# All projections first, and the row maxima moved from tile to tile: the first attention of a four-layer kernel

## The chip, the core and the metric

The kernel runs as one program on one core of a Trainium2 chip. The time is that of the device, in microseconds (us), and a comparison takes the median over several executions. A profile is one further execution, recorded by the hardware profiler. TensorE (PE) multiplies matrices and writes PSUM, VectorE (DVE) and ScalarE (ACT) read PSUM and write SBUF, GpSimd (POOL) works on SBUF, and SyncE (SP) here only issues DMAs. ACT and POOL issue DMAs too, between their other instructions.

## What is computed

Two sequences of 512 tokens, 256 features each, pass four layers (attention, routed experts, gated linear attention, attention with routed experts), each followed by a layer norm. The change lies in the first attention alone, of 16 heads with 16 features:

```python
q = heads(x @ wq + bq); k = heads(x @ wk + bk); v = heads(x @ wv + bv)
scores = jnp.einsum('bhqd,bhkd->bhqk', q, k) / jnp.sqrt(jnp.float32(hd))
scores = scores + (bias + causal)[None]      # slope of the head times (key - query); causal mask
attn = jax.nn.softmax(scores, axis=-1)
out = jnp.einsum('bhqk,bhkd->bhqd', attn, v)
return out.transpose(0, 2, 1, 3).reshape(B, S, D) @ wo + bo
```

## The kernel before, in words

The first stage handles 8 groups G of 4 heads (4 groups per sequence). Its steps are these.

**Projections.** `project(n)`, n = 0 to 7, is one fp32 product of 128 features of q or k for one sequence (n below 4: sequence 0). Each result becomes three bf16 parts: ACT writes the high part (`proj_high`, L2064), DVE the rest (L2119), ACT the middle part (`proj_mid`, L2069), DVE the third (L2123). `project_v(u)` makes v for 256 tokens, and `copy_v(u)` on DVE adds its bias; PE waits for the first of these copies ahead of projection 7, and for all four (`v_copied`) ahead of the first `scores_t`. In the trace an fp32 matmul has two records, so that one projection is 4 of them.

**Stacks.** SP stores the parts of n in DRAM (`store_parts`, L1756). Six DMAs on SP (`stack_q`, L1765) and six on POOL (`stack_k`, L1831) bring them back as rows of `QK_STACK`, a tile with 112 rows for q and one for k, in which 7 slots times 16 features hold the pieces of a product of higher precision than bf16. The seventh slot holds position, slope, and, in two of its rows, the negated row maximum (a high and a low bf16 part), so that the matrix product subtracts it.

**Pass one.** `fill(k)`, 11 per group, 88 in all, computes scores with the query on the partitions (L1940) and the mask (L1943), in a ring of three PSUM banks; `maxes(k)` on DVE (L2143) takes their row maxima. After the first fill of the next group, `turn_maxima` (L1957) transposes the group's 16 columns of maxima to rows; ACT (`max_high`, L2079) and DVE (`max_low`, L2154) split them in two bf16 parts, `MAX_HL`. SP stores these 8 KB in DRAM (`store_maxima`, L1770) and POOL loads them into the two rows of the q stack (`load_maxima`, L1836).

**Pass two.** In 32 units u = (G, j), `scores_t(G, j, x)` (L1969, L1972) computes the scores again with the key on the partitions, two heads for x = 0 and two for x = 1. Only its first call in a group waits for the group's maxima, and each call waits for the exponential (L2096, on ACT) that last read its banks. `values(G, j)` (L1984) multiplies with v, beside which stands a column of ones, so that the sums of the softmax come out too. `copy_ot(G - 1)` (L2085) copies a finished group out of PSUM, `turn_back` (L1995) transposes it and `normalise` divides. PE works through one list: for each unit, the next unit's two `scores_t`, this unit's `values`, and between them 2 to 5 fills. The first 17 fills (`FIRST_FILLS`) run ahead of all units.

**Other traffic.** After `stack_q(4)` SP issues the loads of `wo`, X (the residual, 1 MB) and the output bias; both of the latter count on the semaphore `x_in`, for which POOL waits before it adds the bias to X (L1854). After that SP loads the weights of the experts, 1.5 MB for each group from the third on (`load_experts`, L1783 and L1784).

Of the kernel before, what the change touches and what calls it, by code (L numbers as in the profile page):

```python
# [14 lines left out]
P = 128  # L15
# [60 lines left out]
def program(nc, io, out):  # L76
    with ExitStack() as ctx:  # L77
# [83 lines left out]
        QK_STACK = [cut(21504 + 8192 * n, 8192, BF16).rearrange("p (h t) -> p h t", h=H) for n in range(2)]  # L161
        STACK_ROWS = [[t[s:ROWS:SLOTS7, :, :] for s in range(SLOTS7)] for t in QK_STACK]
# [6 lines left out]
        max_rows = nc.dram_tensor("max_rows", (GROUPS, 2, 4 * QT, P), BF16, kind="Internal").ap()  # L169
# [106 lines left out]
        MAX_ROWS = slice(SLOTS7 * 4 + BIAS_SLOT, ROWS, SLOTS7 * 8)  # L276
# [38 lines left out]
        for r, use in enumerate(RING):  # L315
            late = use[0] == "maxima" and RING[r + 1][0] == "fill"
            if not late:
                TAKES.append(use)
            if r and RING[r - 1] not in TAKES:
                TAKES.append(RING[r - 1])  # L320
# [6 lines left out]
        def stack_slot(n, w, s):  # L327
# [3 lines left out]
            return (STACK_ROWS[w][s][:, h:h + heads, c * S:(c + 1) * S],  # L331
                    scratch[w, SLOT_PARTS[w][s], HD0 * h:HD0 * (h + heads), c * S:(c + 1) * S]
                    .rearrange("(h d) t -> d h t", d=HD0))

# [1412 lines left out]
        def _(sp):  # L1747
# [19 lines left out]
            def store_maxima(k):  # L1767
                sp.wait_ge(sem("a_taken"), TAKEN["maxima", k])
                wait(sp, sem(f"maxima_stored{k % 2}"), 16 * (k // 2))
                sp.dma_start(max_rows[k].rearrange("a q n -> q a n"), MAX_HL[:, k % 2, :, :])\  # L1770
                    .then_inc(sem(f"maxima_stored{k % 2}"), 16)

# [20 lines left out]
            store_maxima(0)  # L1793
            for n in (4, 5):
                store_parts(n)
            stack_q(3)
            for n in (6, 7):
                store_parts(n)
# [4 lines left out]
            store_maxima(1)  # L1803
            store_maxima(2)
            for w in range(2):
                sp.wait_ge(sem(f"parts_stored{w}"), 64)
            for k in range(3, GROUPS):
                load_experts((k - 3,))
                store_maxima(k)
# [7 lines left out]
        def _(pool):  # L1817
# [3 lines left out]
            def load_bias_rows(c):  # L1821
                for w in range(2):
                    pool.dma_start(STACK_ROWS[w][BIAS_SLOT][:, :, c * S:(c + 1) * S], io["a_bias"][w])\
# [9 lines left out]
            def load_maxima(k):  # L1833
                b, g = k // 4, k % 4
                pool.wait_ge(sem(f"maxima_stored{k % 2}"), 16 * (k // 2 + 1))
                pool.dma_start(QK_STACK[0][MAX_ROWS, 4 * g:4 * g + 4, b * S:(b + 1) * S],  # L1836
                               max_rows[k].rearrange("a (h i) n -> a h (i n)", i=QT))\
# [489 lines left out]
```

## Time and profile before

| | |
|---|---|
| median of 3 runs | 1076.49 us (1075.85 to 1077.66) |
| the profiled execution's own time | 1077.06 us |
| its span | 1075.3 us |
| busy: PE, DVE, ACT, POOL | 978.5, 621.8, 406.7, 318.7 us |
| mean granted TensorE clock | 0.969 |
| first stage of attention | 0 to about 140 us of the span |

The change touches the first stage only. The span runs from the first to the last instruction that the profiler recorded; the profiled execution's own time is 1.8 us longer. Busy time is the time in which an engine executes, the clock is given as a share of 2.4 GHz.

### The profile page before, as it was taken

The page shows a single profiled execution, that of the slowest core. Times are in us where ns is not written, and L with a number is a line of the kernel's source. Part 1 is how long each engine was busy: PE and PEld are TensorE (multiplying, and loading weights), DVE is VectorE, ACT ScalarE, POOL GpSimd, SP SyncE. Part 2 cuts the span into 40 slices and gives each one's busy share as a digit, 9 for nine tenths or more (in the row PEclk, how much of TensorE's full clock was granted, in tenths as well). Part 3 has the DMA queues.
Part 4 walks back from the last instruction along what each step waited for, and adds up shares of the span by engine and source line. Part 5 has one row for each costly group of instructions (what it writes and reads, how often), then busy time and mean ns, then how long its engine had stood idle before and what let it go on. Part 6 is the DMA issues. An engine that isn't in the chain of part 4 may idle for free. (4 is left out here: it accounts for less than half of the span.)

```text
span 1075.3 us, 15651 instructions
## 1 busy us (share of the span) xinstructions
PE 978.5 (91%) x5461; PEld 713.8 (66%) x5462; DVE 621.8 (58%) x1314; ACT 406.7 (38%) x850; POOL 318.7 (30%) x395
## 2 busy tenths in 40 slices
PE   7879889999949998789999999999998799999994
PEld 3434455665623454568888888888887578888883
DVE  3656444222243457777777777877776665454445
ACT  2335642211205322255555555455555232222222
POOL 4420002000050555323343343343421224334320
PEclk8989999999969999999999999999999899999998
DMA  7744453011132000011112111112010214433311
GB/s 216 228 142 155 154 188 108 10 35 49 32 122 79 1 1 18 14 40 40 41 40 79 40 40 41 40 40 71 19 41 1 59 57 137 127 113 104 118 58 40
DMA packets 40962, 78.95 MB, mean 73 GB/s; under 512 B 5944, under 2 KB 25544, under 8 KB 40888
## 3 DMA queue, kind: packets, MB, share of 16 engines
q1 hardware_dynamic: 36120, 68.05, 19.6%
q0 software_dynamic: 3088, 8.33, 2.5%
q10 hardware_dynamic: 1680, 1.61, 0.5%
q8 instruction: 44, 0.72, 0.3%
q14 instruction: 30, 0.25, 0.1%
HBM read 68.66 MB, written 9.31 MB: 73 GB/s over the span
## 5 line engine op out<-in xcount | busy, mean ns | idle before, releaser
L1628 POOL CAST WP_high<-A 128x256 fp32r<-128x256 f32 x128 | 52.9, 413 | 238.2 <-DVE rinv L1414 231.8
L1314 ACT ACTIVATE A<-PS,negmax 128x128 f32<-128x128 f32 (+3 forms) x128 | 67.6, 528 | 130.1 <-DVE negmax L1408 130.1
L1630 POOL TENSOR_TENSOR WP_low<-A,WP_high 128x256 fp32r<-128x256 f32 x128 | 98.7, 771 | 10.2
L1519 ACT ACTIVATE A<-PS 128x512 f32<-128x512 f32 x50 | 29.8, 598 | 143.3 <-PE PS L1559 143.2
L1701 DVE TENSOR_TENSOR A<-PS,A 128x512 f32<-128x512 f32 x44 | 30.4, 691 | 84.6 <-PE PS L1559 80.9
L1559 PE MATMUL PS<-XT_high,W_high 128*128 128x512 f32 x200 | 78.3, 392 | 0.5 <-DVE XT_low L1261 0.5
L1559 PE MATMUL PS<-XT_high,W_low 128*128 128x512 f32 x200 | 78.0, 390 | 0.0
L1559 PE MATMUL PS<-XT_low,W_high 128*128 128x512 f32 x200 | 77.8, 389 | 0.0
L1417 DVE TENSOR_SCALAR A<-A,rinv 128x128 f32<-128x128 f32 (+3 forms) x128 | 74.8, 584 | 4.5
L2143 DVE TENSOR_REDUCE negmax<-PS 128x1 f32<-128x384 f32 (+3 forms) x88 | 53.5, 638 | 34.5 <-PE PS L1943 34.4
L1652 POOL CAST W_high<-A 128x768 fp32r<-128x768 f32 x25 | 29.7, 1188 | 139.0 <-PE PS L1571 126.4
L1175 PE MATMUL PS<-ident,A 128*128 128x128 f32 x320 | 58.8, 282 | 11.5 <-DVE A L1417 11.3
L1400 DVE SCALAR_TENSOR_TENSOR QK_low<-PS,QK_high 128x512 fp32r<-128x512 f32 x64 | 43.9, 685 | 35.1 <-ACT QK_high L1306 35.1
L1408 DVE TENSOR_REDUCE negmax<-PS 128x1 f32<-128x128 f32 (+3 forms) x128 | 61.3, 479 | 2.1 <-PE PS L1168 2.1
L1422 DVE TENSOR_TENSOR PT_low<-PS,PT_high 128x128 fp32r<-128x128 f32 (+3 forms) x128 | 61.2, 478 | 0.3 <-ACT PT_high L1321 0.3
L1153 PE MATMUL PS<-XTD_high,WP_high 128*128 128x512 f32 x128 | 56.1, 438 | 3.4 <-DVE XTD_low L1261 1.8
L1321 ACT ACTIVATE PT_high<-PS 128x128 fp32r<-128x128 f32 (+3 forms) x128 | 55.0, 430 | 7.5 <-PE PS L1175 7.5
L1306 ACT ACTIVATE QK_high<-PS 128x512 fp32r<-128x512 f32 x64 | 38.2, 597 | 43.1 <-PE PS L1153 42.9
L476 PE MATMUL PS<-A 128*128 x120 | 54.3, 595 | 0.0
L650 DVE TENSOR_TENSOR A<-A,PS 128x512 f32<-128x512 f32 x23 | 15.8, 687 | 64.4 <-PE PS L476 64.4
L2096 ACT ACTIVATE A<-PS 128x1024 f32<-128x1024 f32 (+3 forms) x64 | 43.2, 701 | 25.3 <-PE PS L1972 24.7
L1414 DVE RECIPROCAL rinv<-rowsum 128x1 f32<-128x1 f32 x128 | 21.0, 164 | 52.1 <-ACT A L1314 47.8
(282 smaller groups left out, 2615.2 us busy)
## 6 DMA issues: line engine op xcount, KB each, us to landing
A<-in_w_qkv SPq DMA_DIRECT2D x16, 768.0 KB, 4.5
A<-in_w_chunks SPq DMA_DIRECT2D x25, 384.0 KB, 3.3
A<-in_L_w_gate_up SPq DMA_DIRECT2D x8, 1024.0 KB, 5.2
A<-in_L_w_down SPq DMA_DIRECT2D x8, 512.0 KB, 6.1
A<-in_w_o SPq DMA_DIRECT2D x16, 256.0 KB, 2.7
A<-cw_rows SPq DMA_DIRECT2D x8, 512.0 KB, 3.9
qk_parts<-A SPq DMA_DIRECT2D x8, 384.0 KB, 3.1
A<-qk_parts SPq DMA_DIRECT2D x18, 128.0 KB, 3.5
```

The lines of the kernel that those rows point to most:

```text
L476: ins = nc.tensor.matmul(PS[:, 2 * g + p, :], XT[:, k, n * P:(n + 1) * P] if shared else XIT[:, p, k, :], A[:, bass.ds(at + (k * 2 + g) * ...
L1153: ins = nc.tensor.matmul(PS[:, bank, :], WP[m % 2][w][:, w_at:w_at + P], XTD_HL[x][:, k, b * S:(b + 1) * S], start=k == 0 and x + w == 0, ...
L1175: ins = nc.tensor.transpose(PS[:, 2 + N % 2, j * P:(j + 1) * P], PB1[:, N % 4, j * P:(j + 1) * P], ident[:, :])
L1314: nc.scalar.activation(PB1[:, N % 4, 0:w], PS[:, N % 2, 0:w], ACT.Exp, bias=negmax[:, N % 8:N % 8 + 1], accum_out=rowsum[:, N % 8:N % 8 + ...
L1321: nc.scalar.activation(pt_block(PT_HL[0], N), turned(N), ACT.Copy).then_inc(sem("d_pt_high"), 1)
L1408: nc.vector.tensor_reduce(negmax[:, N % 8:N % 8 + 1], PS[:, N % 2, 0:(N % QT + 1) * P], AX_X, ALU.max, negate=True).then_inc(sem("d_max"), 1)
L1417: nc.vector.tensor_scalar(PB1[:, N % 4, 0:w], PB1[:, N % 4, 0:w], rinv[:, N % 8:N % 8 + 1], None, ALU.mult).then_inc(sem("d_norm"), 1)
L1422: nc.vector.tensor_tensor(pt_block(PT_HL[1], N), turned(N), pt_block(PT_HL[0], N).bitcast(F32), ALU.subtract).then_inc(sem("d_pt_low"), 1)
L1559: ins = nc.tensor.matmul(PS[:, 2 * g + u % 2, :], W_HL[c % 4][w][:, at:at + P], XT_HL[x][:, k, b * S:(b + 1) * S], start=k == 0 and x + w ...
L1628: nc.gpsimd.tensor_copy(WP[m % 2][0][:, half], raw).then_inc(sem("d_w_high"), 1)
L1630: nc.gpsimd.tensor_tensor(WP[m % 2][1][:, half], raw, WP[m % 2][0][:, half].bitcast(F32), ALU.subtract)\
L2143: nc.vector.tensor_reduce(negmax0[:, b, at:at + (n - 1) * QT + 1:QT], PS[:, ring_bank(use), 0:n * w].rearrange("p (h k) -> p h k", h=n), AX_X,
```

## The change

Four edits go together.

1. **Projections.** `project(4)` to `project(7)` move ahead of `fill(0)`. `project_v(2)` and `project_v(3)` follow fills 11 and 13 instead of 15 and 16. ACT and DVE interleave their four passes over neighbouring projections, and SP stores parts 4 to 7 in one run.
2. **Maxima.** The DRAM tensor `max_rows` goes. `move_maxima(eng, k)` issues two DMAs from `MAX_HL` straight into the two rows of the q stack, each of 16 times 128 bf16 values (4 KB). Groups 0 and 1 are issued by ACT, groups 2 to 7 by POOL, all of them behind POOL's addition to X; before, POOL had loaded group 2 ahead of it. `max_low(0)` follows `maxes(11)` directly. The stack is laid out as (sequence, head, token) instead of (head, both sequences' tokens), so that four heads of one row are 4 KB in one piece.
3. **Copy.** `copy_ot(G - 1)` stands behind both exponentials of the unit (G, 0), instead of between them.
4. **Expert loads.** Those of slot k - 3 wait until the maxima of group k are split. Before, they were issued as soon as the store of group k - 1 had been.

The diff (lines that only follow from the new layout or repeat a pattern are left out):

```diff
-        QK_STACK = [cut(21504 + 8192 * n, 8192, BF16).rearrange("p (h t) -> p h t", h=H) for n in range(2)]
-        STACK_ROWS = [[t[s:ROWS:SLOTS7, :, :] for s in range(SLOTS7)] for t in QK_STACK]
+        QK_STACK = [cut(21504 + 8192 * n, 8192, BF16).rearrange("p (c h t) -> p c h t", c=B, h=H) for n in range(2)]
+        STACK_ROWS = [[t[s:ROWS:SLOTS7, :, :, :] for s in range(SLOTS7)] for t in QK_STACK]
...
-        max_rows = nc.dram_tensor("max_rows", (GROUPS, 2, 4 * QT, P), BF16, kind="Internal").ap()
...
-        MAX_ROWS = slice(SLOTS7 * 4 + BIAS_SLOT, ROWS, SLOTS7 * 8)
+        MAX_ROWS = [SLOTS7 * d + BIAS_SLOT for d in (4, 12)]
...
+            late = use[0] == "maxima" and RING[r + 1][0] == "fill" and use[1] > 0
...
-            return (STACK_ROWS[w][s][:, h:h + heads, c * S:(c + 1) * S],
+            return (STACK_ROWS[w][s][:, c, h:h + heads, :],
...
+        def moved(k):
+
+            return (f"max_rows_first{k}", 32) if k < 2 else (f"max_rows_in{k % 2}", 32 * (k // 2))
+
+        def move_maxima(eng, k):
+
+            b, g = k // 4, k % 4
+            eng.wait_ge(sem("a_taken"), TAKEN["maxima", k])
+            for a, row in enumerate(MAX_ROWS):
+                eng.dma_start(QK_STACK[0][row:row + 1, b, 4 * g:4 * g + 4, :].rearrange("p h t -> p (h t)"),
+                              MAX_HL[:, k % 2, a, :]).then_inc(sem(moved(k)[0]), 16)
...
-            def store_maxima(k):
-                sp.wait_ge(sem("a_taken"), TAKEN["maxima", k])
-                wait(sp, sem(f"maxima_stored{k % 2}"), 16 * (k // 2))
-                sp.dma_start(max_rows[k].rearrange("a q n -> q a n"), MAX_HL[:, k % 2, :, :])\
-                    .then_inc(sem(f"maxima_stored{k % 2}"), 16)
...
-            store_maxima(0)
-            for n in (4, 5):
+            for n in range(4, 8):
                 store_parts(n)
             stack_q(3)
-            for n in (6, 7):
-                store_parts(n)
...
-            store_maxima(1)
-            store_maxima(2)
...
             for k in range(3, GROUPS):
+                sp.wait_ge(sem("a_taken"), TAKEN["maxima", k])
                 load_experts((k - 3,))
-                store_maxima(k)
...
-                    pool.dma_start(STACK_ROWS[w][BIAS_SLOT][:, :, c * S:(c + 1) * S], io["a_bias"][w])\
+                    pool.dma_start(STACK_ROWS[w][BIAS_SLOT][:, c, :, :], io["a_bias"][w])\
...
-            def load_maxima(k):
-                b, g = k // 4, k % 4
-                pool.wait_ge(sem(f"maxima_stored{k % 2}"), 16 * (k // 2 + 1))
-                pool.dma_start(QK_STACK[0][MAX_ROWS, 4 * g:4 * g + 4, b * S:(b + 1) * S],
-                               max_rows[k].rearrange("a (h i) n -> a h (i n)", i=QT))\
-                    .then_inc(sem(f"max_rows_in{k % 2}"), 16)
...
-            load_maxima(0)
...
-            load_maxima(1)
-            load_maxima(2)
...
-            for k in range(3, GROUPS):
-                load_maxima(k)
+            for k in range(2, GROUPS):
+                move_maxima(pool, k)
...
-                    pe.wait_ge(sem(f"max_rows_in{G % 2}"), 16 * (G // 2 + 1))
+                    pe.wait_ge(sem(moved(G)[0]), moved(G)[1])
...
+            for n in range(4, 8):
+                project(n)
             pe.wait_ge(sem("consts_in"), 64)
             for k in range(FIRST_FILLS):
                 fill(k)
-                if k >= N_FILLS and k < N_FILLS + 4:
-                    project(4 + k - N_FILLS)
-                if k in (15, 16):
-                    project_v(k - 13)
+                if k in (11, 13):
+                    project_v(k // 2 - 3)
...
-            for n in range(4):
+            for n in range(2):
                 proj_high(n)
                 proj_mid(n)
+            for n in range(2, 8):
+                proj_high(n)
+                if n % 4 == 3:
+                    proj_mid(n - 1)
+                    proj_mid(n)
+                elif n > 4:
+                    proj_mid(n - 1)
...
-                wait(act, sem(f"maxima_stored{k % 2}"), 16 * (k // 2))
+                if k >= 2:
+                    act.wait_ge(sem(moved(k - 2)[0]), moved(k - 2)[1])
...
             max_high(0)
-            for n in range(4, 8):
-                proj_high(n)
-                proj_mid(n)
+            move_maxima(act, 0)
...
-                    if (j, x) == (0, 0) and G > 0:
+                    if u == 2 and x == 0:
+                        move_maxima(act, 1)
+                    if (j, x) == (0, 1) and G > 0:
                         copy_ot(G - 1)
...
-            def proj_parts(n):
+            def proj_rest(n):
                 c, j, w = PROJ[n]
+                wait(dve, sem("a_parts"), n - 1)
...
+            def proj_third(n):
...
-                if k % N_FILLS == 1 and k > N_FILLS:
+                if k == N_FILLS:
+                    max_low(0)
+                if k % N_FILLS == 1 and k > 2 * N_FILLS:
...
-            for n in range(4):
-                proj_parts(n)
+            for n in range(2):
+                proj_rest(n)
+                proj_third(n)
+            for n in (2, 3):
+                proj_rest(n)
+            for n in (2, 3):
+                proj_third(n)
             copy_v(0)
             copy_v(1)
+            proj_rest(4)
+            for n in range(5, 8):
+                proj_rest(n)
+                if n < 7:
+                    proj_third(n - 1)
             for k in range(FIRST_FILLS):
                 maxes(k)
-                if k >= N_FILLS and k < N_FILLS + 4:
-                    proj_parts(4 + k - N_FILLS)
-                if k in (15, 16):
-                    copy_v(k - 13)
+                if k < 2:
+                    proj_third(6 + k)
+                if k in (11, 13):
+                    copy_v(k // 2 - 3)
```

ACT around the first maxima. L2079 (after: L2077) is `max_high`, L2064 and L2069 (after: L2054, L2059) are the high and middle parts of the projections, L2096 (after: L2092) is the exponential. Before (three more such pairs and the first exponentials follow):

```order
L2064 ACTIVATE A<-PS,bqk 128x512 [waits proj_done]
L2069 ACTIVATE A<-A 128x512 [waits a_proj_rest]
L2079 ACTIVATE A<-PS 16x128 [waits a_filled]
L2064 ACTIVATE A<-PS,bqk 128x512 [waits proj_done]
L2069 ACTIVATE A<-A 128x512 [waits a_proj_rest]
```

After, where L343 is a DMA of `move_maxima`:

```order
L2054 ACTIVATE A<-PS,bqk 128x512 [waits proj_done]
L2059 ACTIVATE A<-A 128x512 [waits a_proj_rest] x2
L2077 ACTIVATE A<-PS 16x128 [waits a_filled]
L343 DMA A<-A 1x16x128 [waits a_taken]
L343 DMA A<-A 1x16x128
L2092 ACTIVATE A<-PS 128x1024 [waits a_scores_t] x2
L2092 ACTIVATE A<-PS 128x2x384 [waits a_scores_t] x2
L2077 ACTIVATE A<-PS 16x128 [waits a_filled]
L2092 ACTIVATE A<-PS 128x2x256 [waits a_values,a_scores_t]
L343 DMA A<-A 1x16x128 [waits a_taken]
L343 DMA A<-A 1x16x128
L2092 ACTIVATE A<-PS 128x2x256 [waits a_values,a_scores_t]
```

The four projections' passes moved ahead of `max_high(0)`, the two DMAs of group 0 follow it, and those of group 1 stand between the two exponentials of unit (0, 2).

POOL from the last bias rows on. L1831 is `stack_k`, L1836 `load_maxima`, L1854 (after: L1844) the addition to X. Before:

```order
L1823 DMA A<-in_a_bias 16x16x512 x2
L1836 DMA A<-max_rows 2x4x512 [waits maxima_stored0]
L1831 DMA A<-qk_parts 16x8x512 [waits stacked_k1,parts_stored1]
L1831 DMA A<-qk_parts 16x8x512 x5
L1831 DMA A<-qk_parts 16x8x512 [waits stacked_k0,parts_stored1]
L1831 DMA A<-qk_parts 16x8x512 x5
L1836 DMA A<-max_rows 2x4x512 [waits maxima_stored1]
L1836 DMA A<-max_rows 2x4x512 [waits maxima_stored0]
L1854 ISA
L1854 TENSOR_TENSOR X<-X,biasrow 128x2048 [waits x_in]
```

After:

```order
L1823 DMA A<-in_a_bias 16x8192 x2
L1831 DMA A<-qk_parts 16x8x512 [waits stacked_k1,parts_stored1]
L1831 DMA A<-qk_parts 16x8x512 x5
L1831 DMA A<-qk_parts 16x8x512 [waits stacked_k0,parts_stored1]
L1831 DMA A<-qk_parts 16x8x512 x5
L1844 ISA
L1844 TENSOR_TENSOR X<-X,biasrow 128x2048 [waits x_in]
L343 DMA A<-A 1x16x128 [waits a_taken]
L343 DMA A<-A 1x16x128
```

The three loads of maxima ahead of the addition are gone, and group 2's two DMAs stand behind it.

PE from the values' projections to the first fills. L1897 (after: L1887) is a projection of q or k, L1913 (after: L1903) one of v, L1940 (after: L1930) a fill. Before:

```order
L1913 MATMUL PS<-A,XT 128x256 [waits w_v0]
L1913 MATMUL PS<-A,XT 128x256 x3
L1913 MATMUL PS<-A,XT 128x256 [waits a_proj_rest]
L1913 MATMUL PS<-A,XT 128x256 x3
L1940 MATMUL PS<-A 128x128 [waits stacked_k0,bias_rows_in0,stacked_q0,consts_in]
L1940 MATMUL PS<-A 128x128 x3
```

After:

```order
L1903 MATMUL PS<-A,XT 128x256 [waits w_v0]
L1903 MATMUL PS<-A,XT 128x256 x3
L1903 MATMUL PS<-A,XT 128x256 [waits a_proj_rest]
L1903 MATMUL PS<-A,XT 128x256 x3
L1887 MATMUL PS<-XT,A 128x512 [waits a_proj_rest,xT_in1]
L1887 MATMUL PS<-XT,A 128x512 x5
L1887 MATMUL PS<-XT,A 128x512 [waits v_copied]
L1887 MATMUL PS<-XT,A 128x512
L1930 MATMUL PS<-A 128x128 [waits stacked_k0,bias_rows_in0,stacked_q0,consts_in]
```

The projections 4 to 7, eight matmuls, stand ahead of the fill that waits for the stacks.

## Rows read from the trace of the kernel before

**Rows 1.** Timeline of PE, 0 to 66 us: start, duration, engine, idle before.
```profile
14.01 3.62 PE L1913 MATMUL PS<-A,XT 128*128 128x256 f32 x16
22.11 0.58 PE L1940 MATMUL PS<-A 112*128 112x128 bf16 x4 [4.49 <-DMA A<-qk_parts]
...
29.55 1.94 PE L1897 MATMUL PS<-XT,A 128*128 128x512 f32 x4
...
44.73 0.59 PE L1969 MATMUL PS<-A 112*128 112x512 bf16 x2 [3.14 <-issue]
...
65.57 1.04 PE L1969 MATMUL PS<-A 112*128 112x512 bf16 x2 [7.19 <-DMA A<-max_rows]
```
**Rows 2.** Timeline of DVE, 20 to 60 us.
```profile
23.16 6.82 DVE L2143 TENSOR_REDUCE negmax<-PS 128x4 f32<-128x512 f32 x12 [3.77 <-PE PS L1943]
32.25 0.75 DVE L2119 SCALAR_TENSOR_TENSOR A<-PS,bqk,A 128x512 f32<-128x512 f32 x1 [2.27 <-ACT A L2064]
...
43.89 0.74 DVE L2132 TENSOR_TENSOR A<-PS,biasrow 128x256 f32<-128x256 f32 x2
...
54.66 0.27 DVE L2154 TENSOR_TENSOR A<-PS,A 16x128 bf16<-16x128 f32 x1
```
**Rows 3.** Timelines of ACT's and SP's DMA issues, and of POOL.
```profile
2.30 0.50 ACTq L2051 DMA_DIRECT2D ident<-in_ident  x1
...
53.88 0.78 SPq L1802 DMA_DIRECT2D biasrow<-in_L_attn_bo  x1
...
82.73 0.46 SPq L1784 DMA_DIRECT2D A<-in_L_w_down  x1
...
74.05 4.55 POOL L1854 TENSOR_TENSOR X<-X,biasrow 128x2048 f32<-128x2048 f32 x1
83.69 0.55 POOL L1836 DMA_DIRECT2D A<-max_rows  x1 [5.09 <-DMA max_rows<-A]
```
**Rows 4.** DMA issues in six short stretches: KB each, us to landing.
```profile
A<-qk_parts POOLq DMA_DIRECT2D x6, 128.0 KB, 4.1
...
biasrow<-in_L_attn_bo SPq DMA_DIRECT2D x1, 128.0 KB, 8.8
...
max_rows<-A SPq DMA_DIRECT2D x1, 8.0 KB, 8.2
...
A<-max_rows POOLq DMA_DIRECT2D x1, 8.0 KB, 2.1
...
A<-in_L_w_down SPq DMA_DIRECT2D x1, 512.0 KB, 5.9
...
A<-max_rows POOLq DMA_DIRECT2D x1, 8.0 KB, 5.1
```
**Rows 5.** Four windows: busy PE, PEld, DVE, ACT, POOL; granted clock, DMA share, GB/s.
```profile
29.70:62.60 32.90, 24.35 (x137) 12.38 (x135) 18.93 (x35) 10.66 (x18) 8.71 (x17) 0.92 0.82 238
54.00:61.50 7.50, 4.26 (x42) 2.01 (x41) 5.31 (x10) 1.37 (x4) 0.00 (x0) 0.94 0.99 276
47.50:50.00 2.50, 2.50 (x16) 0.85 (x14) 1.25 (x2) 1.43 (x2) 0.00 (x0) 0.50 0.33 118
65.50:70.50 5.00, 4.93 (x27) 2.42 (x28) 1.38 (x2) 0.98 (x2) 0.00 (x0) 0.50 0.00 0
```
**Rows 6.** Timelines of PE, ACT and DVE, 79 to 127 us.
```profile
79.15 0.60 PE L1969 MATMUL PS<-A 112*128 112x512 bf16 x2
...
83.06 0.50 PE L1969 MATMUL PS<-A 112*128 112x384 bf16 x2 [0.87 <-ACT A L2096]
...
90.08 0.60 PE L1969 MATMUL PS<-A 112*128 112x512 bf16 x2
...
126.80 0.50 PE L1969 MATMUL PS<-A 112*128 112x384 bf16 x2 [0.81 <-ACT A L2096]
...
81.49 0.60 ACT L2085 ACTIVATE A<-PS 128x512 f32<-128x512 f32 x1 [0.57 <-PE PS L1984]
...
80.84 0.27 DVE L2154 TENSOR_TENSOR A<-PS,A 16x128 bf16<-16x128 f32 x1
```

More of the change, by code:

```diff
@@ L315, in program @@
         for r, use in enumerate(RING):
-            late = use[0] == "maxima" and RING[r + 1][0] == "fill"
+            late = use[0] == "maxima" and RING[r + 1][0] == "fill" and use[1] > 0
             if not late:
@@ L1923, in stacked @@
             def stacked(w, b, h, lo, hi):
-                return QK_STACK[w][0:ROWS, h, b * S + lo:b * S + hi]
+                return QK_STACK[w][0:ROWS, b, h, lo:hi]
             def fill(k):
```

## The prediction

> **What bounds the kernel now.** I read the list of waits (longest first), then the timelines of the four engines through the first stage, then the DMA issues and windows. After this stage PE waits for a DMA only in places that the change does not touch, so the question is when the stage ends. PE goes through one fixed list, and three of its waits matter. Ahead of the first fill it stands for 4.49 us until the stacks have landed, ahead of the first scores_t of group 0 for 3.14 us, and ahead of group 1's for 7.19 us, the only wait for maxima in the stage [rows 1]. The reader should see what the last one is made of. Group 1's maxima are split by 54.93 (54.66 + 0.27) [rows 2], their store stands in SP's queue behind X and the bias and takes 8.2 us to land, and the load after it takes 2.1 [rows 4]. A steady group takes 10.93 us (79.15 to 90.08), with one wait of 0.87 us for ACT [rows 6].
>
> I follow three moments of the span: T0, when the first scores_t of group 0 starts (now 44.73), T1 for group 1 (65.57) and T2 for group 2 (79.15) [rows 1, 6].
>
> **T0.** The values' projections end at 17.6, where PE now idles. Four projections go there, 1.8 us each by the start of one and of what follows it (a record of 1.94, of which the next overlaps some) [rows 1]: to 24.7. The stacks have landed by then (22.11), so that wait is covered, and the fills start 2.6 us later than now. DVE needs 1.5 us from the end of a projection to the end of its rest pass (31.49 to 33.00) [rows 1, 2], so its first maxima start at 26.1. Twelve of them take 6.82 us [rows 2], and two third-part passes now stand between them, 0.65 each (an estimate from the 0.75 of the rest pass, which the next instruction overlaps). The transpose, which waits for the eleventh, then runs at 26.1 + 6.2 + 1.3 = 33.6. Behind it PE has two values' projections of 1.8 (half of 3.62) [rows 1] and at most two fills of 0.45: to 38.2. The last copy of v takes 0.74 [rows 2], plus 0.2 of hand-over: 39.1. The moved rows must be there too. The split ends at 34.5, ACT has nothing else to do, and an issue costs it 0.5 [rows 3], so the second DMA goes out at 35.0. Its landing is what no row shows: it lies between 2.1 us (the same 8 KB, quiet engines) and 8.2 (behind X). I take 4.1, the landing of POOL's stack DMAs beside SP's traffic, as the engines are saturated there [rows 4]: 39.1, no wait. **T0 = 39.1, 5.6 earlier.** The four projections' passes cost ACT and DVE nothing more than this; their cover is the projections on PE.
>
> **T1.** From T0 to the wait of group 1 PE takes 13.64 us now (65.57 - 7.19 - 44.73). In it stand 2.5 us at half the clock, after 3.14 us of idleness [rows 1, 5]; without the idle time I take 1.1 off (0 to 1.25). ACT now waits for the split and issues two DMAs between two exponentials; scores_t(0, 3, 1) and values(0, 2) are queued behind that, and I add 0.3 for them (0 to 1.3). So PE is ready at 39.1 + 12.8 = 51.9. The split, 10.2 us after T0 now, ends at 48.2, the second issue starts at 48.7, and with 4.1 us it has landed at 52.8. **T1 = 52.8, 12.8 earlier**; the wait of 7.19 becomes 0.9.
>
> **T2.** From T1 to T2 it takes 13.58 us now, with 4.93 us of PE's work at half the clock after the long wait [rows 1, 5, 6]. At full clock this is 2.5 less: 11.1, so PE is ready at 63.9. But group 2's maxima are now issued by POOL behind its addition to X, 4.55 us [rows 3], which waits for X and the bias, landed at 62.7 now (53.9 + 8.8) [rows 3, 4]. SP issues them earlier, since parts 4 to 7 are ready early, and what sets them is the sum of the bytes: 32.9 us at 238 GB/s are 7.83 MB from 29.7 on, and at the 276 GB/s of a full stretch [rows 5] they take 28.4 us: 58.1. The addition ends at 62.7, the second issue starts 0.6 later, and it lands after 2.1 us, since nothing else is in flight: 65.4. **T2 = 65.4, 13.75 earlier**, with a new wait of 1.5.
>
> **The copy.** In groups 2 to 5 the copy of the sums first waits 0.57 for the values [rows 6], and the second exponential stands behind both. With the copy last, it starts right after the first, and scores_t(G, 1, 1) no longer waits its 0.87; the copy lies beside the next fill. That is 4 x 0.87 = 3.5 [rows 6]. I bound it at 1.15 each, as the second exponential starts 1.15 earlier (0.57 of waiting and the copy of 0.6). In groups 6 and 7, without fills, the wait is 0.81 [rows 6], but values(G, 0) then wants the copy at its old time; I take 0.5 each (0 to 0.81). **4.5 in all.**
>
> **At no cost.** The expert loads start a group later, but the group itself is earlier, and PE has no wait for them in this stage or the next. The bias rows are the same bytes in longer pieces; as the first pair lands with the weights, I give the start of the projections 0.5 us either way. Two issues on POOL instead of one cost 0.6 where POOL idles.
>
> **Sum**, against the profiled execution's 1077.06: 13.75 + 4.5 = 18.25 less is 1058.8. The median of the runs is 0.57 lower: **1058.2**.
>
> **A rule against a row.** POOL's 8 KB, issued a microsecond after SP's expert weights, landed after 5.1 us instead of 2.1 [rows 4], almost with the last byte of those 1.5 MB (83.7 + 5.1 against 82.7 + 5.9) [rows 3]. The Trainium skill (DMA: Bandwidth & Descriptors, Queues, rings and completion order) says that each DMA engine takes turns between the queues, packet by packet. By that a small DMA on ACT's own queue would pass the backlog, and T1 would be ready-bound, near 52; by the row it would land with the backlog. My 4.1 us lies between, and the row's reading is the first rival.
>
> **Rivals.** *First: the moved rows land with all that is queued ahead of them.* For it speaks the row just named. At 35.0 the queued bytes are 7.83 MB less stacks 3 and 4 (24 DMAs of 128 KB) and the loads behind them (1.44 MB), 3.24 MB, which end at 41.4: T0 = 41.5. Group 1's rows end with the bias at 58.1, T1 = 58.2, after 3.9 us of idleness that brings the half clock back; T2 = 58.2 + 11.1 + 1.2 (half of 2.5) = 70.5, 8.7 earlier. With the copy 13.2 less: 1063.3. Against it: the load of group 0 landed in time under heavy traffic.
>
> *Second: X lands by 56.6* (291 GB/s), and POOL is no bound. T2 = 63.9, 1.5 less: 1056.7.
>
> *Third: the clock falls during the fills*, in which PE waits for DVE half of the time for 8 us. The two values' projections then cost 3.6 more, T1 = 56.4, T2 = 67.5: 1060.3. Against it: in the steady groups it holds.
>
> *Fourth, slower than before: the moves of groups 3 to 7 fall behind the expert loads*, which the same semaphore now releases, on SP beside POOL. From the split to the next group's scores_t there are 8.97 us (81.11 to 90.08) [rows 6], 8.1 with the faster copy. The second issue plus 5.1 makes 5.7; if it ends with the weights, 1.6 + 5.9 = 7.5 [rows 3, 4]. Each microsecond above 8.1 is paid five times. It decides from 3.65 us each, a landing 11.8 after the split; at 12.6 the kernel takes 1080.7. No row lands so late.
>
> **Chances.** The forecast 0.55, the first rival 0.20, the second 0.12, the third 0.08, the fourth 0.03, no difference (some early wait that I miss eats all) 0.02. The range goes from all gains at their bounds (T2 = 63.9 and 6.2 for the copy: 1055.0) to the first rival with 3 us for the copy (1065). 0.2%, or 2.2 us, is what a measurement of this kernel tells from no change. Faster 0.95, the same 0.02, slower 0.03.
>
> **What would show it.** First fill near 24.7 with no wait for stacks, PE at full clock from there to T0; T0 near 39; a wait for the moved rows under 1 us at T1, and its landing near 4 us; POOL's addition starting near 58 and a wait of 1 to 2 us for maxima at T2; groups of about 10.1 us with no wait of scores_t for ACT; no wait for maxima after group 2. Most wrong would be a landing of 7 us or more for the moved rows, or X landing far from 58.

## The result, and the profile after

The changed kernel takes 1062.49 us (median of 4 runs, 1061.45 to 1063.59), the kernel before beside it 1076.62 (1075.85 to 1077.66): a ratio of 0.9868 [0.9851, 0.9885], 14.1 us or 1.3% faster. The forecast was 1058.2, with a range of 1055 to 1065. The time is 4.3 us above the forecast and near the 1063.3 of the first rival. The profiled execution took 1063.59 us.

The page of the changed kernel, its span and the busy time of each engine:

```profile
span 1061.8 us, 15645 instructions
...
PE 975.9 (92%) x5461; PEld 714.2 (67%) x5462; DVE 622.1 (59%) x1314; ACT 405.9 (38%) x850; POOL 320.5 (30%) x399
```

PE worked 2.6 us less than before and the span is 13.5 us shorter, so nearly all of it is waiting that went. The timeline of PE (start, duration, line, idle before) shows where, against [rows 1] and [rows 6]:

```profile
17.50 7.03 PE L1887 MATMUL PS<-XT,A 128*128 128x512 f32 x16
24.37 0.39 PE L1930 MATMUL PS<-A 112*128 112x128 bf16 x4
...
26.76 0.34 PE L1930 MATMUL PS<-A 112*128 112x384 bf16 x1 [1.11 <-DVE negmax L2144]
...
33.40 0.28 PE L1947 MATMUL PS<-ident,negmax 128*16 128x128 f32 x1
...
39.17 0.59 PE L1959 MATMUL PS<-A 112*128 112x512 bf16 x2 [0.71 <-DMA A<-A]
...
55.01 1.04 PE L1959 MATMUL PS<-A 112*128 112x512 bf16 x2 [2.94 <-DMA A<-A]
...
68.48 0.60 PE L1959 MATMUL PS<-A 112*128 112x512 bf16 x2
...
78.38 0.60 PE L1959 MATMUL PS<-A 112*128 112x512 bf16 x2
...
111.48 0.50 PE L1959 MATMUL PS<-A 112*128 112x384 bf16 x2 [0.30 <-ACT A L2092]
...
143.93 5.07 PE L457 MATMUL PS<-rw,XT 128*128 128x8 f32 x32 [0.34 <-ACT XT L544]
```

The four projections (17.50) fill the idle time in which PE had waited for the stacks, and the fills start without a wait. T0 is 39.17, T1 55.01 with a wait of 2.94 for the moved rows (`A<-A`), T2 68.48 without a wait; a steady group takes 9.90 us (68.48 to 78.38). The router's matmuls, the first work behind the stage that both kernels have alike, start at 143.93; before, they started at 159.69. The stage ends 15.8 us earlier.

Timelines of ACT, SP, POOL around the moves, to be read beside [rows 3]; the later ones are ACT's copy of the sums:

```profile
34.32 1.49 ACTq L343 DMA_DIRECT2D A<-A  x2
...
48.04 1.15 ACTq L343 DMA_DIRECT2D A<-A  x2
...
29.66 8.56 SPq L1767 DMA_DIRECT2D qk_parts<-A  x4
38.31 7.70 SPq L1776 DMA_DIRECT2D A<-qk_parts  x12
...
46.69 0.48 SPq L1803 DMA_DIRECT2D X<-in_x  x1
47.20 3.92 SPq L1804 DMA_DIRECT2D biasrow<-in_L_attn_bo  x1
...
58.68 4.52 POOL L1844 TENSOR_TENSOR X<-X,biasrow 128x2048 f32<-128x2048 f32 x1 [14.24 <-DMA biasrow<-in_L_attn_bo]
63.15 1.01 POOL L343 DMA_DIRECT2D A<-A  x2
...
69.23 1.94 ACT L2092 ACTIVATE A<-PS 128x1024 f32<-128x1024 f32 x2 [0.28 <-PE PS L1962]
71.05 0.60 ACT L2083 ACTIVATE A<-PS 128x512 f32<-128x512 f32 x1
```

DMA issues in short stretches (KB each, median us to landing), beside [rows 4]: the two of ACT's first pair, each by itself; the last two DMAs of the stacks; X; the bias and ACT's second pair; POOL's pair for group 2; POOL's pair for a later group beside the expert loads.

```profile
A<-A ACTq DMA_DIRECT2D x1, 4.0 KB, 2.9
...
A<-A ACTq DMA_DIRECT2D x1, 4.0 KB, 4.1
...
A<-qk_parts SPq DMA_DIRECT2D x2, 128.0 KB, 8.2
...
X<-in_x SPq DMA_DIRECT2D x1, 1024.0 KB, 10.2
...
biasrow<-in_L_attn_bo SPq DMA_DIRECT2D x1, 128.0 KB, 11.4
A<-A ACTq DMA_DIRECT2D x2, 4.0 KB, 6.4
...
A<-A POOLq DMA_DIRECT2D x2, 4.0 KB, 1.6
...
A<-A POOLq DMA_DIRECT2D x2, 4.0 KB, 4.9
```

The same 4 KB take 1.6 us when nothing else is in flight and 6.4 at 48.6. The last of the stacks, issued near 45.5, has landed by about 54 (45.4 + 8.5), the moved rows land at 55.0, X at 56.9, the bias at 58.6.

Windows (busy PE, PEld, DVE, ACT, POOL; granted clock, DMA share, GB/s), beside [rows 5]:

```profile
30.00:35.00 5.00, 4.84 (x22) 2.69 (x22) 4.29 (x9) 0.27 (x1) 1.22 (x3) 0.66 1.02 313
45.00:50.00 5.00, 3.93 (x37) 2.06 (x36) 4.22 (x9) 1.45 (x4) 0.00 (x0) 1.00 1.08 266
...
52.50:55.00 2.50, 0.00 (x0) 0.00 (x0) 0.94 (x2) 0.00 (x0) 0.00 (x0) 0.77 1.12 315
...
55.00:60.00 5.00, 4.99 (x27) 2.47 (x28) 1.39 (x2) 1.04 (x2) 1.32 (x1) 0.50 0.36 111
...
143.80:154.40 10.60, 10.47 (x42) 7.41 (x42) 5.11 (x30) 3.38 (x4) 0.00 (x0) 0.68 0.58 208
```

The DMA engines are full from 45 to 55, PE stands idle for 2.9 us in the third window, and behind it works at 1.2 GHz for 5 us. So T1 to T2 takes 13.47 us, as before (13.58).

**Where the rest of the gain went.** The stage ends 15.8 us earlier, the span 13.5. The difference lies behind the stage, in code that the change does not touch: from the start of the router's matmuls to the end the kernel before takes 915.6 us (1075.3 - 159.69) and this one 917.9. The last window shows a place. It covers the router's first matmuls up to the same point as the window of the kernel before that follows here, takes 1.6 us more, and has a clock of 0.68 instead of 0.81; the remaining 0.7 us were not traced.

```profile
159.50:168.50 9.00, 8.81 (x41) 6.09 (x42) 4.59 (x30) 3.43 (x5) 0.00 (x0) 0.81 0.70 250
```

Over 13 profiles of kernels that differ only in this stage, that remainder lies anywhere from 913.8 to 920.2 us, and three profiles of the changed kernel itself have 917.6 to 918.1. So one profile prices the code behind the stage only to a few microseconds. How much of this spread is chance, and how much follows from the version ahead of it, is not shown: the stretch of the last window takes 10.4 us in all three profiles of the changed kernel, but also in x_late, proj_only and all_late, 7.1 in copy_between, and 8.8 in the other six, the kernel before among them. The stage itself repeats better, but not to tenths: T0 and T1 of the changed kernel lie up to 1.3 us apart in its three profiles, R in two of them 0.2 apart and in the third 1.3 later.

### The profile page after: what moved, and what is told of

Its sections match the earlier page's. It is cut to its first block and busy times, and to the rows that moved or that the text cites. A ratio compares the mean times of both kernels' runs of the same rounds, so it can differ in the third digit from the quotient of the medians.

```text
span 1061.8 us, 15645 instructions
## 1 busy us (share of the span) xinstructions
PE 975.9 (92%) x5461; PEld 714.2 (67%) x5462; DVE 622.1 (59%) x1314; ACT 405.9 (38%) x850; POOL 320.5 (30%) x399
## 5 line engine op out<-in xcount | busy, mean ns | idle before, releaser
L1530 ACT ACTIVATE A<-PS 128x512 f32<-128x512 f32 x50 | 29.8, 598 | 143.1 <-PE PS L1570 143.1
L1332 ACT ACTIVATE PT_high<-PS 128x128 fp32r<-128x128 f32 (+3 forms) x128 | 55.1, 431 | 7.5 <-PE PS L1186 7.5
L661 DVE TENSOR_TENSOR A<-A,PS 128x512 f32<-128x512 f32 x23 | 15.8, 687 | 64.7 <-PE PS L487 64.7
L2092 ACT ACTIVATE A<-PS 128x1024 f32<-128x1024 f32 (+3 forms) x64 | 42.6, 706 | 25.9 <-PE PS L1962 23.2
```

Source lines behind the costliest of these rows:

```text
L1332: nc.scalar.activation(pt_block(PT_HL[0], N), turned(N), ACT.Copy).then_inc(sem("d_pt_high"), 1)
```

## Experiments

The experiments come in three sets: again to copy_between, proj_only to move2_first, again2 to all_late. Each set ran on one chip, with the kernel before beside it, whose medians were 1080.23, 1078.21 and 1077.78 us. In the second set its 19 executions went from 1073.4 to 1083.1, so times of different sets compare only by their ratios. T0, T1, T2 are the starts of the first scores_t of groups 0, 1, 2, in brackets the wait for the maxima's rows ahead; R is the start of the router's matmuls, "rest" the span less R.

| kernel | T0 | T1 | T2 | R | rest | median us | ratio to before |
|---|---|---|---|---|---|---|---|
| before | 44.73 | 65.57 (7.19) | 79.15 | 159.7 | 915.6 | 1076.62 | |
| changed | 39.17 (0.71) | 55.01 (2.94) | 68.48 | 143.9 | 917.9 | 1062.49 | 0.9868 [0.9851, 0.9885] |
| again | 40.44 (1.24) | 56.02 (2.69) | 68.31 | 143.8 | 917.6 | 1063.99 | 0.9853 [0.9829, 0.9878] |
| x_late | 39.60 (1.01) | 55.36 (2.86) | 68.63 (1.83) | 144.1 | 919.6 | 1065.30 | 0.9863 [0.9841, 0.9885] |
| x_late_move2 | 40.76 (1.73) | 56.35 (2.70) | 67.64 | 143.1 | 918.4 | 1061.32 | 0.9832 [0.9813, 0.9850] |
| copy_between | 40.24 (0.37) | 56.35 (3.21) | 69.75 | 150.3 | 913.8 | 1066.52 | 0.9874 [0.9852, 0.9895] |
| proj_only | 45.88 (7.40) | 62.48 (2.87) | 74.25 | 154.8 | 918.9 | 1075.29 | 0.9973 [0.9953, 0.9994] |
| moves_only | 44.41 | 61.75 (3.09) | 73.04 | 148.5 | 915.8 | 1065.95 | 0.9892 [0.9870, 0.9913] |
| copy_only | 44.05 | 63.62 (6.58) | 76.72 | 152.2 | 918.5 | 1072.50 | 0.9950 [0.9927, 0.9973] |
| move2_first | 39.74 | 55.34 (2.70) | 68.12 | 143.6 | 918.7 | 1063.26 | 0.9869 [0.9837, 0.9900] |
| again2 | 40.47 (1.04) | 56.26 (2.90) | 69.73 | 145.2 | 918.1 | 1065.26 | 0.9879 [0.9857, 0.9902] |
| stack4_late | 39.83 (0.42) | 52.57 | 64.22 | 139.7 | 916.5 | 1058.51 | 0.9823 [0.9797, 0.9849] |
| all_late | 38.36 | 51.10 | 62.75 | 139.1 | 920.2 | 1058.55 | 0.9819 [0.9794, 0.9844] |

### What makes the second pair of moves late

The rows of group 1, issued at 48.6, took 6.4 us. My theory at first was the traffic of wo, X and the bias, 1.4 MB issued up to 2.5 us ahead of the rows. The rival was the way from tile to tile on ACT's queue itself. First the changed kernel once more (again), without an edit:

> The changed kernel once more, unaltered, for its own spread and as the companion of the three beside it. Its four runs lay at 1061.5 (twice), 1063.4 and 1063.6 us, and its profiled execution gave back 1.6 us in the routing step, where the half clock lasted longer than in the profile of before. If that is chance of the clock, the runs spread again over some 2 us and a second profile has the half clock elsewhere; if it belongs to the kernel, the same stretch runs at half clock again, for the same time. T0, T1 and T2 (the first scores_t of groups 0, 1, 2) should come out at 39.2, 55.0 and 68.5 within 0.5 us in either case.

T0 and T1 come 1.3 and 1.0 us later than in the first profile, outside the 0.5 expected; T2 and R are within 0.2, as the clock stayed up longer behind the wait. Then X, wo and the bias held back until group 1's rows have landed:

```diff
             stack_q(4)
+            sp.wait_ge(sem("max_rows_first1"), 32)
             sp.dma_start(W_A[3], io["L0_attn_wo"].rearrange("(k p) n -> p k n", p=P)).then_inc(sem("w_o0"), 16)
```

> The loads of wo, X and the output bias are held back on SP until group 1's moved rows have landed. Theory A (traffic): the rows, which landed 6.4 us after their issue with all this in flight, now take 2 to 4 us; T1 falls from 55.0 to about 52, and PE keeps the full clock behind it. The addition to X then starts near 59 to 60 and ends near 64, so the rows of group 2, behind it on POOL, come at 66 to 67: T2 about 66.5 instead of 68.5, with a wait of 3 us for the rows. Time: 1 to 2 us below the changed kernel. Theory B (route): two small DMAs issued by ACT take this long by themselves; T1 stays near 55 and the time is the same or above, since X is later.

Its timelines of PE and SP, and then the landings of SP's last DMAs of the stacks and of ACT's pair:

```profile
55.36 0.61 PE L1960 MATMUL PS<-A 112*128 112x512 bf16 x2 [2.86 <-DMA A<-A]
68.63 0.60 PE L1960 MATMUL PS<-A 112*128 112x512 bf16 x2 [1.83 <-DMA A<-A]
...
55.33 0.38 SPq L1803 DMA_DIRECT2D A<-in_L_attn_wo  x1
```

```profile
A<-qk_parts SPq DMA_DIRECT2D x4, 128.0 KB, 8.2
...
A<-A ACTq DMA_DIRECT2D x2, 4.0 KB, 6.1
```

X was not in flight (wo is issued at 55.33, when the rows are there), and the wait is the same: 2.86 against 2.94. My theory fell, and this run fits the rival, the route. But the stacks were still in flight: their last DMA landed at 55.1, the rows at 55.3. That was a third theory. The second wait, 1.83, is group 2's rows behind POOL's late addition.

The same with group 2's move ahead of that addition:

```diff
             stack_k(4)
+            move_maxima(pool, 2)
             pool.wait_ge(sem("x_in"), 32)
...
-            for k in range(2, GROUPS):
+            for k in range(3, GROUPS):
```

> As x_late, and POOL issues group 2's two DMAs ahead of its addition to X. Theory A: T1 about 52 and T2 = T1 + 11.1, about 63.2, with no wait for rows at all; 4 to 5 us below the changed kernel. Theory B: T1 near 55, T2 near 68.5, time unchanged. If T1 falls but T1 to T2 still takes 13.5 us, it is not the half clock that stretched group 1.

The second wait is gone. The first is not: T1 is 56.35, where the theory of X in flight wanted 52. Behind it, 2.70 us, the clock stayed up, as its window shows, and T1 to T2 took 11.29 us instead of 13.47:

```profile
56.35:61.35 5.00, 4.91 (x42) 2.57 (x42) 3.32 (x6) 2.87 (x5) 0.91 (x2) 1.00 0.78 256
```

To tell the stacks from the route, their last quarter (`stack_q(4)` and `stack_k(4)`, 12 DMAs of 128 KB) was held back behind group 1's rows, and wo, X and the bias behind group 2's; POOL issues the rows of groups 2 to 4 ahead of its addition (stack4_late). Up to the landing of group 1's rows only the stack differs from x_late.

```diff
             stack_q(3)
+            sp.wait_ge(sem("max_rows_first1"), 32)
             stack_q(4)
+            sp.wait_ge(sem("max_rows_in0"), 32)
...
             stack_k(3)
+            pool.wait_ge(sem("max_rows_first1"), 32)
             stack_k(4)
+            for k in range(2, 5):
+                move_maxima(pool, k)
             pool.wait_ge(sem("x_in"), 32)
...
-            for k in range(2, GROUPS):
+            for k in range(5, GROUPS):
```

> The last twelve stack DMAs (q and k of stack 4, 1.6 MB, not needed before group 6) are held back on SP and POOL until group 1's moved rows have landed, and wo, X and the bias until group 2's have; POOL adds to X behind the move of group 4. Holding X back alone changed nothing: the rows of group 1 were issued near 49 and landed after 6.3 us, 1.6 us behind the last stack packets. Theory A2 (the rows land with the stack traffic that was in flight when they were issued): with stack 3 alone drained by then, they land in 1.6 to 3 us, T1 = T0 + 12.8, about 52, no wait above 0.5 us, full clock behind it, T2 = T1 + 11.1, about 63.3; 4 to 5 us below the changed kernel, near 1058 to 1059 where the changed one has 1063. Theory B (the route from ACT costs 6 us beside any work): T1 stays at 55 to 56.

PE at T0, T1 and T2, the landing of ACT's pair, and two windows, one around its issue and one from its issue to its landing:

```profile
39.83 0.59 PE L1964 MATMUL PS<-A 112*128 112x512 bf16 x2 [0.42 <-DMA A<-A]
...
52.57 0.59 PE L1964 MATMUL PS<-A 112*128 112x512 bf16 x2
...
64.22 0.60 PE L1964 MATMUL PS<-A 112*128 112x512 bf16 x2
```

```profile
A<-A ACTq DMA_DIRECT2D x2, 4.0 KB, 1.7
```

```profile
45.00:50.00 5.00, 4.38 (x42) 2.40 (x39) 4.22 (x8) 0.79 (x3) 0.00 (x0) 1.00 0.52 136
...
48.70:51.10 2.40, 1.83 (x19) 1.07 (x16) 2.08 (x4) 0.93 (x3) 0.00 (x0) 1.00 0.02 3
```

The same two DMAs, issued from 48.70 on, land in 1.7 and 1.8 us. The last DMA of stack 3 has landed at 48.8, and the DMA share up to their landing is 0.02. There is no wait at T1, the clock stays up, and T2 comes at 64.22. The route is not slow; the traffic of the last stack, which was in flight in the changed kernel and in x_late, was the cause. Against again2, the changed kernel on the same chip, R is 5.5 us earlier: 0.6 at T0, 3.1 from T0 to T1, 1.8 from T1 to T2. In the time it is 6.8 us (1065.26 - 1058.51), more than the 4 to 5 expected and more than the stage gives, as the rest was 1.6 shorter in this profile too. Against the kernel before it is 19.3. T1 to T2 took 11.65 us where 11.1 was expected.

> The changed kernel unaltered, on the same chip as the two beside it, so that they compare with it and not only with the one before. 1061.5 to 1064; the wait at T1 2.5 to 3 us. Its group 1 takes 11.3 us where the clock happens to stay up behind that wait, and 13.5 where the half clock falls into it, as the profiles so far show both.

The third of that set holds everything back as far as it goes (all_late): the stores of parts 4 to 7 behind group 0's rows, stack 3 behind group 1's, SP's rest behind group 2's (POOL's part is left out here).

```diff
             stack_q(2)
+            sp.wait_ge(sem("max_rows_first0"), 32)
             for n in range(4, 8):
                 store_parts(n)
+            sp.wait_ge(sem("max_rows_first1"), 32)
             stack_q(3)
+            sp.wait_ge(sem("max_rows_in0"), 32)
             stack_q(4)
...
```

> The whole background is moved away from the moved rows: parts 4 to 7 are stored once group 0's rows have landed, stack 3 is loaded once group 1's have, stack 4, wo, X and bias once group 2's have. Theory A2: group 0's rows land in under 3 us, so that T0 is set by the last copy of v alone (38.8 to 39.3 by an undisturbed start, 0.5 to 1.2 less than now), group 1's rows in about 2, T1 = T0 + 12.8, T2 = T1 + 11.1 = 63. About 5.5 us below the changed kernel. It is the version I would keep, unless group 4's first fill near 83 has to wait for stack 3, which was loaded by about 60.

T0, T1 and T2 come 1.5 us earlier still, but group 7 gives some back. Its wait, and the second of its two DMAs:

```profile
111.43 0.60 PE L1966 MATMUL PS<-A 112*128 112x512 bf16 x2 [0.87 <-DMA A<-A]
```

```profile
A<-A POOLq DMA_DIRECT2D x1, 4.0 KB, 7.5
```

This DMA lands beside an expert load and a store of zeros of 1.9 MB. In the changed kernel it has both beside it too and takes 5.0; why it took 7.5 here no run shows. R is 0.5 earlier than in stack4_late, the time the same, 1058.55 us. These two are the fastest versions; they can't be told apart.

### Whether POOL's addition binds group 2

`move_maxima(pool, 2)` ahead of the addition, alone, in the changed kernel (move2_first; the diff is that of x_late_move2 without SP's wait).

> The changed kernel with group 2's two DMAs ahead of the addition to X on POOL. In the trace after, the addition ended at 63.2 and the rows were there by 65.3, 3.2 us ahead of T2 at 68.5, so that this should change nothing (within 0.5 us). If POOL's order did hold T2, as the forecast had it, it would gain 1 us or more.

T2 is 68.12 instead of 68.48, and the time 1063.26 us, a ratio of 0.9869 where the changed kernel has 0.9868. Group 2's rows are there in time either way.

### The parts one by one

The copy back between the exponentials in the changed kernel (copy_between), and the late copy alone in the kernel before (copy_only):

```diff
-                    if (j, x) == (0, 1) and G > 0:
+                    if (j, x) == (0, 0) and G > 0:
                         copy_ot(G - 1)
```

> The changed kernel with the copy of the sums between the two exponentials again. In the trace the four steady groups shrank from 10.93 to 9.90 us and the last two from 7.96 to 7.49, 5.1 us together. If the copy's place alone did this, the groups go back to 10.93 and 7.96, T0 to T2 stay, and the kernel is 5 us slower than the changed one. If the groups shrank for another reason (the loads' new places, the direct moves), the time changes by less than 2 us. My forecast had 4.5 for it.

> The kernel before with the copy behind both exponentials, and nothing else. By the waits of before it should give 4.5 to 5 us, 1.0 in each of four steady groups and 0.5 in each of the last two: 0.9955 of before. If it gives much less, the direct moves or the loads' places had a part in the shorter groups.

PE of copy_between has its old wait again, and ACT of copy_only the copy behind both exponentials:

```profile
84.60 0.50 PE L1959 MATMUL PS<-A 112*128 112x384 bf16 x2 [0.87 <-ACT A L2092]
```

```profile
77.47 1.94 ACT L2096 ACTIVATE A<-PS 128x1024 f32<-128x1024 f32 x2 [0.28 <-PE PS L1972]
79.29 0.60 ACT L2085 ACTIVATE A<-PS 128x512 f32<-128x512 f32 x1
```

From T2 to R it is 80.54 us with the copy between (copy_between and before) and 75.45 with it late (changed and copy_only): 5.09, the same both ways. As copy_only has the expert loads of before, their later issue neither gave nor cost anything here. In times it is 2.5 us (1066.52 against 1063.99) and 5.7 (1072.50 against 1078.21). In the profiles the first is small because copy_between had the shortest rest of all, 913.8; its median of 1066.52 would fit that. The trace is the better measure here.

The order of the projections alone (proj_only), and the moves and the late copy with the old order (moves_only):

```diff
             stack_q(2)
+            for n in range(4, 8):
+                store_parts(n)
             store_maxima(0)
-            for n in (4, 5):
-                store_parts(n)
             stack_q(3)
-            for n in (6, 7):
-                store_parts(n)
             stack_q(4)
...
             project_v(1)
+            for n in range(4, 8):
+                project(n)
             pe.wait_ge(sem("consts_in"), 64)
...
```

> The kernel before with the new order of the projections alone; maxima through DRAM, copy between the exponentials, POOL's and SP's maxima where they were, except that SP stores group 0's behind parts 4 to 7. If each edit's gain stands by itself, T0 falls by 5.6 us and the kernel is about 5 us faster. If the edits need each other, the store of group 0's maxima is now stuck on SP behind four stores (about 38 us) and then takes two landings of 3 to 7 us: T0 stays between 44 and 50, group 1 still waits for its own store behind X, and the time is within 3 us of before, on either side.

> The changed kernel with the projections in their old order (direct moves and the late copy stay). T0 should be near 44.7, since the last copy of v sets it. Group 1's rows are issued near 55.5, while stack 4, wo and X are still in flight: with the traffic theory they land 5 to 8 us later, T1 about 61 to 62.5 (before 65.6), after a wait of 3 to 4 us. With the copy's 5 us the kernel is 8 to 9 us faster than before, 5 to 6 slower than the changed one. If the route by itself costs under 4 us, T1 is below 60.

PE and SP of proj_only at T0; then PE at T1 in moves_only, and landings there: ACT's second pair, POOL's last DMA of the stacks and X.

```profile
45.88 1.01 PE L1967 MATMUL PS<-A 112*128 112x512 bf16 x2 [7.40 <-DMA A<-max_rows]
...
39.87 0.48 SPq L1770 DMA_DIRECT2D max_rows<-A  x1
```

```profile
61.75 0.61 PE L1961 MATMUL PS<-A 112*128 112x512 bf16 x2 [3.09 <-DMA A<-A]
```

```profile
A<-A ACTq DMA_DIRECT2D x2, 4.0 KB, 6.5
...
A<-qk_parts POOLq DMA_DIRECT2D x1, 128.0 KB, 5.9
...
X<-in_x SPq DMA_DIRECT2D x1, 1024.0 KB, 8.3
```

Without the moves the early projections wait at T0: PE is ready at 38.5, but the store of the maxima stands behind SP's four stores until 39.87 and the way through DRAM follows. T0 is no earlier than before; only T1 and T2 gain. R is 4.9 us earlier than before, in moves_only 11.2, of which 5.1 is the copy. In moves_only the stacks do not account for the landing alone: the rows, the second of them issued at 55.2, land at 61.7, 2.6 us behind the last stack (53.2 + 5.9) and just ahead of X (53.8 + 8.3). There wo and X were part of what they waited behind, or of what slowed them. By the traces then: projections 4.9, moves 6.1, copy 5.1, together 16.1; all three in one kernel give 15.8. A part's share is no surer than 2.0 us, as copy_only, whose code is that of before up to T1, has T1 2.0 us earlier than the profile of before. By the times, proj_only is 2.9 us faster than before (0.6 to 5.1), copy_only 5.7 (2.9 to 7.9 by its ratio) and moves_only 12.3, where 8 to 9 were expected. The order of the projections is worth 4.9 us at R but 2.7 in the medians, when moves_only is taken against move2_first, the changed kernel's nearest version on that chip; the rests of these two profiles differ by 2.9 the other way.

## Why the prediction was in its range and not on its number

**T0 was right, and by luck to the tenth.** Forecast 39.1, measured 39.17, with the steps nearly on their numbers: fills from 24.37 (24.7), the transpose at 33.40 (33.6), ACT's issues from 34.32 to 35.81 (the second from 35.0 on). The second landing took 4.1 us, as forecast, and it is what ended PE's wait of 0.71; the last copy of v was done at 38.6. Two more profiles of the same kernel have T0 at 40.4 and 40.5, with 4.6 and 4.7 for this landing, so the match is no closer than 1.3 us.

**T1 missed, and the step that failed is "with 4.1 us it has landed at 52.8", for the second pair.** Its issue was right, 48.6 against 48.7. The landing took 6.4, and T1 came at 55.01 instead of 52.8. I had said that PE would be ready at 51.9 (measured 52.07), so the term that was mis-sized is the landing alone, 2.3 us too small. It was a choice between 2.1 and 8.2, and the DMA share of 0.99 in a full stretch [rows 5] spoke for the upper half, since the first 6 us behind the issue were to be full as well. The first rival said so, that the rows land with all that is queued ahead; of this, half was right. They land just behind the stacks, and fast without the last of them (stack4_late), but ahead of X and the bias, issued 1.9 and 1.4 us before them. Its T1 of 58.2 and T2 of 70.5 were too late, and its 1063.3 is near the time by luck, because the rest of the kernel had 2.3 us against it.

**T2 missed.** Forecast 65.4, measured 68.48. The forecast's chain for it was right in its own terms: the bias lands at 58.6 (58.1), the addition ends at 63.2 (62.7), the rows land after 1.6 (2.1) at 65.2 (65.4). But it did not bind, as move2_first shows: PE came later. The failed step is "At full clock this is 2.5 less: 11.1, so PE is ready at 63.9": PE was 2.2 us late from T1, and then took 13.47 us instead of 11.1, as the half clock that I had taken out came back behind a wait of 2.94 us. At full clock the 11.1 was right: 11.29 in x_late_move2 and moves_only.

**The copy was right, and a little larger:** 1.03 a group instead of 0.87 (10.93 to 9.90), and 0.47 instead of 0.5 in the last two; 5.1 against 4.5. The profile counts the 0.87 from the end of the record before it, and without a wait the next matmul starts 0.16 ahead of such an end (71.37 against 71.31 + 0.22).

**The sum.** At the end of the stage 18.25 us were forecast and 15.8 came: 3.1 less at T2, 0.6 more by the copy. The other 2.3 us were lost behind the stage, where I had put nothing: 1.6 in the window with the lower clock, 0.7 not traced. The median lies 1.1 us below the profiled execution where I had 0.57, which gives 0.5 back.

**The other rivals.** The second (X early) was not seen, X and the bias landed at 58.6. The third, the clock in the fills, came in part: 0.66 from 30 to 35, in the first window above. T0 did not move, since DVE, busy with maxima without a pause from 28.41 to 34.03, set the pace there, and the values' projections behind them ran at full clock again (1.89 each, 1.94 before). The fourth was not seen in the changed kernel, whose later moves land after 4.9 us; in all_late there was one such wait, of 0.87.

**The rule against the row.** In the changed kernel the moved rows passed X (55.0 against 56.9), which had been issued before them on another queue; in moves_only they did so by 0.3 us only. There the turns that the Trainium skill (DMA: Bandwidth & Descriptors, Queues, rings and completion order) describes agree with the trace. They did not pass the stacks (6.4 us against 1.7 without the last of them). The same section says that a DMA's semaphore increment is a strongly ordered write, which lands only after every earlier write of that DMA engine, across its queues. That would tie the rows to writes already under way and not to X further back. It fits the landings of the last stack and the rows, 53.9 and 55.0, and 55.1 and 55.3 in x_late; in moves_only, with 59.1 and 61.7, the stacks' writes alone would not explain it. No run here tells it apart from engines that are only slow to take up a new DMA when full.

## What to carry to other kernels

A short transfer that ends a wait should be timed against what is in flight when it is issued, not against its own size: look at the DMA share of that window, and hold back the bulk transfers that nobody waits for yet. Here three waits on semaphores and an earlier place for three moves (stack4_late) made the changed kernel 6.8 us faster. When an edit removes one end of a wait, work out which of the two, the data or the engine, comes last afterwards; and judge parts of some microseconds by landmarks of the trace near them, as the rest of this 1,060 us kernel differed by 6 us between versions that are alike in it.

## What the runs showed of the hardware

- The same pair of 4 KB DMAs took 1.6 to 1.8 us each at a DMA share of 0.02 (POOL's at 63.15, ACT's in stack4_late), 2.9 and 4.1 at a share of 0.76 (34.3 to 39.1), 6.4 at 1.11 (48.5 to 55.0), and about 4.9 beside 1.5 MB of expert weights.
- Half clock behind a wait of one length comes in some executions only. After waits of 2.94 and 2.90 us (changed, again2) PE ran at 0.50, T1 to T2 in 13.47; after 2.69, 2.70 and 3.21 (again, move2_first, copy_between) at 0.66 over 5 us, in 12.29, 12.78 and 13.40, the last with the copy between the exponentials; after 2.70, 2.86, 2.87 and 3.09 (x_late_move2, x_late, proj_only, moves_only) at full clock, in 11.29 where nothing else waited. It was worth up to 2.2 us a time, and a forecast should carry it as a chance.
- SP's issue of the 128 KB bias took 3.92 us at 47.20, where it took 0.78 before [rows 3]. It stood behind a full stretch of transfers (3.19 in again; 0.58 in x_late, issued at 56.3); it delayed nothing here, as SP's next work waits for group 3's maxima.
